# A vision tower on one core: TensorE's keep-warm products ahead of the token attention taken out

### Which function is being tuned?

```python
def reference(x, ...):            # x: (128, 3, 84, 84); 128 images, one on each partition
    # tokenizer
    pe = conv(x, conv_w, 14, 14)                   # 6 x 6 patches of 256 channels
    red = mean over each 3 x 3 window              # 4 windows
    q = _ln(red) @ la_wq
    k_, v_ = split(_ln(win) @ la_wkv)
    agg = softmax(q * scale . k_) . v_             # 8 heads, 9 patches a window
    local_out = red + agg @ la_proj_w + la_proj_b
    gk, gv = split(_ln(local_out) @ ga_wkv)
    gagg = softmax(gq * scale . gk) . gv           # class token over the 4 windows
    cls_out = cls + gagg @ ga_proj_w + ga_proj_b
    patch_out = local_out @ mod_w + mod_b
    h = concatenate([patch_out, cls_out])          # 5 tokens an image
    # attention over the 5 tokens, 16 heads, bias by relative position
    q, k, v = heads(h @ Wq + bq), heads(h @ Wk + bk), heads(h @ Wv + bv)
    h = _layernorm(h + softmax(q . k / 4 + bias) . v)
    # 8 experts, 2 for each token
    gate = softmax(h @ Wg + bg)
    expert_out = relu(h @ W1[e] + b1[e]) @ W2[e] + b2[e]
    return _layernorm(h + sum of the 2 best experts, weighted)
```

### Which lines change?

The constants of the keep-warm products, the function that issues them and its two calls are taken out. Of the schedule, `WARM` named the steps and the products of each, 36 in all, and `WARM_ATTEND` the 28 products behind the last step. Nothing else is touched.

```diff
-        WARM_BANK = 3
...
-        WARM = {50: 4, 51: 4, 52: 4, 53: 6, 54: 6, 55: 4, 57: 4, 58: 4}
-        WARM_ATTEND = 28
...
-            def keep_warm(n):
-
-                for _ in range(n):
-                    nc.tensor.matmul(psum[:, WARM_BANK, 0:P], ident[:], ident[:], start=True, stop=True)
-
             for s in range(STEPS):
...
                 for item in extras(s):
                     turn(item)
-                keep_warm(WARM.get(s, 0))
-            keep_warm(WARM_ATTEND)
```

### What did one profiled run look like?

One profiled execution on the slowest core, in us unless ns is written; L12 is line 12 of the kernel. 1 busy time (PEld: TensorE's weight loads), 2 busy tenths in 40 slices (PEclk: granted clock), 3 DMA queues, 4 the chain that ended last, 5 costly groups with the idle time before them and its releaser, 6 DMA issues.

```text
span 418.8 us, 6789 instructions
## 1 busy us (share of the span) xinstructions
PE 341.3 (81%) x2234; PEld 303.9 (73%) x2234; DVE 279.1 (67%) x598; ACT 176.5 (42%) x454; POOL 173.5 (41%) x190
## 2 busy tenths in 40 slices
PE   2998799998999899966667848969959999999600
PEld 2797789997888788844346747869948999989500
DVE  2632446866387648649978698676447999978335
ACT  2555255554556555533411200322314776765100
POOL 2332264566345545348522122413632435332073
PEclk9999899998999999998889987988969999999955
DMA  8998997230000000500230000000263377660033
GB/s 282 385 143 241 353 350 279 83 125 2 0 2 0 2 2 6 196 0 8 92 101 2 3 0 0 0 6 13 81 204 107 116 238 246 176 205 25 27 86 102
DMA packets 31158, 44.89 MB, mean 107 GB/s; under 512 B 3884, under 2 KB 25880, under 8 KB 31128
## 3 DMA queue, kind: packets, MB, share of 16 engines
q1 hardware_dynamic: 30168, 41.88, 31.3%
q0 software_dynamic: 960, 2.62, 2.1%
HBM read 34.02 MB, written 10.49 MB: 106 GB/s over the span
## 4 chain that ended last, share of the span: by engine, by line
PE 32%; issue 25%; POOL 15%; DVE 13%; SPq 8%; ACT 3%; DMA 2%; POOLq 0%; DVEq 0%; ACTq 0%
PE psum L847 12%; PE psum L776 11%; SPq L441 8%; POOL w_lo L1209 7%; PE psum L888 3%; PE psum L760 3%; PE psum L812 2%; POOL x_rows L1217 2%; POOL att_prod L1234 2%; DMA rel_rows<-in_L_attn_rel_emb_dram 2%; POOL rstd L1103 1%; POOL w_lo L1193 1%; PE psum L854 1%; ACT kv L593 1%; DVE prod L1337 1%
## 5 line engine op out<-in xcount | busy, mean ns | idle before, releaser
L1295 DVE TENSOR_TENSOR patch_lo<-psum,patch_hi 126x384 fp32r<-126x384 f32 x72 | 31.9, 485 | 55.1 <-ACT patch_hi L556 55.1
L1209 POOL TENSOR_TENSOR w_lo<-w_raw,w_hi 128x512 fp32r<-128x512 f32 x24 | 33.4, 1394 | 62.7 <-ACT w_hi L675 62.6
L776 PE MATMUL psum<-conv_hi,patch_hi 126*128 126x258 f32 x180 | 55.1, 306 | 0.0
L1113 POOL TENSOR_TENSOR redsum<-redsum,cen 128x258 f32<-128x258 f32 x32 | 24.9, 777 | 66.2 <-ACT cen L566 66.2
L776 PE MATMUL psum<-conv_hi,patch_lo 126*128 126x258 f32 x180 | 52.1, 290 | 0.0
L776 PE MATMUL psum<-conv_lo,patch_hi 126*128 126x258 f32 x180 | 51.8, 288 | 0.0
L776 PEld LDWEIGHTS psum<-conv_lo,patch_hi 126*128 126x128 f32 x180 | 35.2, 196 | 0.0
L776 PEld LDWEIGHTS psum<-conv_hi,patch_hi 126*128 126x128 f32 x180 | 35.2, 195 | 0.0
L776 PEld LDWEIGHTS psum<-conv_hi,patch_lo 126*128 126x128 f32 x180 | 35.0, 195 | 0.0
L665 ACT ACTIVATE h_f<-psum,cols 128x256 f32<-128x256 f32 x48 | 22.8, 476 | 28.5 <-PE psum L985 23.0
L1743 DVE TENSOR_TENSOR h_lo<-h_f,h_hi 128x256 fp32r<-128x256 f32 x48 | 31.6, 658 | 1.7
(11 more groups left out here) (275 smaller groups left out, 989.7 us busy)
## 6 DMA issues: line engine op xcount, KB each, us to landing
w_raw<-in_L_ffn_W_dram SPq DMA_DIRECT2D x14, 1024.0 KB, 5.4
lines<-in_x_dram SPq DMA_DIRECT2D x6, 1764.0 KB, 10.0
x_rows<-zeros SPq DMA_DIRECT2D x1, 3712.0 KB, 18.1
y_rows<-zeros SPq DMA_DIRECT2D x1, 3072.0 KB, 22.2
x_block<-x_rows SPq DMA_DIRECT2D x6, 256.0 KB, 4.0
y_rows<-y_block SPq DMA_DIRECT2D x6, 256.0 KB, 5.9
out_dram<-h SPq DMA_DIRECT2D x5, 128.0 KB, 1.8
conv_raw<-in_L_tok_conv_w_dram SPq DMA_DIRECT2D x1, 588.0 KB, 4.0
```

The costliest lines, as they stand in the source:

```text
L776: last = nc.tensor.matmul(dst, p, w, start=(m == 0), stop=(m == len(passes) - 1))
L1209: nc.gpsimd.tensor_tensor(lo(u), raw, hi(u).bitcast(F32), ALU.subtract).then_inc(pool_lo_done, 1)
L1295: V.tensor_tensor(patch_lo[0:K, t % 2, a:b, :], psum[0:K, PATCH_BANK[(2 * t + g) % 3], 0:(b - a) * P].rearrange("p (k t) -> p k t", t=P), ...
```

### How fast was the old version?

| | |
|---|---|
| median of 3 runs | 418.1 us (415.43 to 420.2) |
| profiled execution, its own time | 420.58 us |
| its span | 418.8 us |
| TensorE matmul busy | 341.3 us (81%) |
| VectorE busy | 279.1 us (67%) |
| mean granted clock of TensorE | 0.928 |
| keep-warm passes (L854) in the trace | 128, from 217.4 to 245.3 us, median 275 ns |
| idle time of TensorE ahead of the first sum of values (L888), behind VectorE | 7.15 us, up to 253.17 us |
| first ten passes of L888, and the next ten | 3.81 us, 2.32 us |

### Faster or slower?

The kernel now needs 0.9% more time.

The changed kernel took 422.26 us (421.38 to 422.86, seven runs) against 418.1 us for the kernel before (415.43 to 420.52, seven runs): a ratio of 1.009, 95% interval 1.006 to 1.0121. That is slower by 0.9%, some 3.8 us (0.009 x 418.1), with 2.5 to 5.1 us inside the interval. The two profiled executions are only 2.3 us apart (spans 418.8 and 421.1), because the profiled execution of the kernel before was longer than each of its seven runs: 420.58 us by its own time. One run of the experiments was in a slow state, 423.56 us with only the twelve earliest products kept: the median of 417.57 us given there counts it (416.84 without it), the ratio does not.

The account below looks back on a forecast made before the run. It took the chain of waits through VectorE, ScalarE and TensorE before the token attention as the bound, with TensorE late rather than full. About 4.0 - 1.7 = +2.3 us gave 420.4 us, 416.5 to 424.0 in 8 cases of 10.

Parts of the forecast that it names:

- Slower, by less than 1%: Whole kernel: 420.4 us, +2.3 us; chances 0.66 within 1%, 0.28 slower by over 1%, 0.06 faster by over 1%.
- The price of the lower clock: Patch stream's end to token attention: clock at 0.50 throughout would cost 6.5 us; somewhat over half expected, about 4.0 us.
- come back halfway: Clock expected to return during the long projections, so somewhat over half of the 6.5 us is paid.
- The output projection between them: Class token's output projection, four passes: 0.9 us more if the clock stayed low for the whole stretch.
- The gain of the removed products: Keep-warm passes ahead of three projections leave the path, ScalarE's copy still awaited: 0.87 + 0.42 + 0.42 = 1.7 us gained.
- The 28 products at the end give and cost nothing: Behind the last projection: they run while VectorE works, then a 7.1 us wait leaves the clock low anyway.
- All behind shifts with it: From the attention to the experts, everything waits for the changed stretch and shifts with it.
- The rival: Same stretch: real work keeps the clock up, only the 1.7 us of removed passes count, 416.4 us; no chance given.

Follow-up runs that it names:

- 24 late ones: Kernel before with only the 24 keep-warm products of steps 53 to 58 kept, the 12 of steps 50 to 52 and last 28 out: 417.51 us, ratio 1.0005.

### Why was the prediction nearly right, and which term was too large?

The main cause is TensorE's clock. With the keep-warm products gone, TensorE was busy for only about half of 214 to 218 us, the granted clock fell from 1.00 to 0.50, and the two Q, K, V projections that VectorE waits for (fourth patch token, class token) ran largely at the lower level: 4.94 and 4.55 us for eight passes that took 2.58 and 2.60 with the clock at 1.00. With the products inside the steps alone taken out the kernel took 421.68 us, 1.0092 of the kernel before; with the 28 at the end alone taken out, 418.05 us (1.0022). With only the twelve earliest products kept it took 417.57 us (ratio 1.0006, 0.9961 to 1.0051), and the fourth token's projection went from 4.92 back to 2.85 us though no instruction near it differed. With each step's products moved out of the gaps and ahead of the step's turns, so that the clock stayed at 1.00, it took 417.78 us (1.0015, 0.9989 to 1.004): the products count by the clock and not by filling the gaps.

Point by point:

- Slower, by less than 1%: the forecast was 420.4 us, +2.3 on 418.1, range 416.5 to 424.0. Measured were 422.26 us and a ratio of 1.009 (1.006 to 1.0121). The direction held, and so did a change within 1%; the size came out at 3.8 to 4.2 us, well over the forecast, and inside the range.
- The price of the lower clock, forecast as about 4.0 us: the size is right, and in part by luck. Against passes at full clock that follow a gap (2.85 us) the two projections lost 2.09 and 1.70 us and a turn 0.26 (0.67 against 0.41), 4.05 together. But the clock did not come back halfway. It was 0.50 from 218 to 230 us and 0.73 on average from 230 to 232, where the fourth token's projection ended (231.81), so that one was slow nearly to its end. For the class token's it was up at the start, fell, and came back toward the end (0.98, 0.50 and 0.67 from 236, 238 and 240 us). The output projection between them, which the forecast put at 0.9 us more in the worst case, lay at the full clock: 1.15 us, and 1.13 to 1.15 at the full clock elsewhere. And the forecast took the price from 2.08 against 1.03 us for four passes, a group behind a gap against one behind other passes; behind a gap they take 1.13 at the full clock.
- The gain of the removed products, forecast as 1.7 us: the step that failed. I subtracted ScalarE's gap of 0.47 us from the length of the products, 1.34 and 0.89. But passes that follow a gap take 2.85 us where those that follow other passes take 2.58, so part of the length comes back, and at the output projection there was no gain at all while the clock was up (2.05 us from the end of the fourth token's projection to its own end without products, 2.00 with them). With the products moved ahead of the turns and the clock still up, the stretch up to the attention's sums was 0.75 us shorter. 4.05 - 0.75 gives 3.3, and the two chains differ by 3.23 us. The two terms can also be counted as the forecast counted them, against passes that follow products: then the gaps did shrink by 1.69 us (0.88, 0.38 and 0.43), as forecast, and the passes grew by 4.84 (2.36, 1.95, 0.27 and 0.26), 0.8 us more than the 4.0. Either way it is the same step: the longer passes behind a gap, 0.8 to 1.0 us in all, are missing from the sum.
- The 28 products at the end give and cost nothing: not contradicted; without them alone the kernel took 418.05 us, 0 to 1.8 us more by the interval. TensorE idles for 7.1 us behind them anyway, and the clock is down when the sums begin.
- All behind shifts with it: held in the two profiles, 165.6 and 165.8 us from the first sum to the end. Over all seven profiles of these kernels that part goes from 164.3 to 166.1 us.
- The rival, that the real work keeps the clock up and the time is 416.4 us, did not come about. The real work of these steps is as thin as 0.97 us in each of two windows of 2 us, and the clock fell at the end of them.

The Trainium skill, page "TensorE: Matmul & The Clock Gate", section "What's actually happening", says that throttled is the default state and that activity releases it, with two levels only. The trace agrees with the levels: the windows read 0.50 or 1.00, with values between only where a change falls inside a window. The same section calls the moment of the change run-variable. Here too: the same four passes of the last window's local projection, behind the same instructions, took 2.08 us in one execution and 1.13 in another. By that rule the loss should differ between runs. The stretch of the two projections does differ between profiles (3.23 us over the kernel before in the changed kernel, 2.67 with the products of the steps alone taken out), but the times do not show it: the seven runs of the changed kernel lie within 1.5 us of each other, 29 runs of the kernel before within 5.8.

What stays open: 3.2 us are seen in the pair of profiles and 3.8 us (2.5 to 5.1) in the ratio. The interval holds both, and the cause of the rest stays open. Single profiles cannot settle it: up to the turn ahead of the last window's local projection, which comes before any keep-warm product, they took from 211.75 to 217.00 us.

### What carries over to other kernels?

Where engines hand tiles to each other one at a time, look at the granted clock of the stretch before judging products whose result nobody reads: here 36 of them cost about 0.75 us on the path, by the profiles, and saved about 4 us. They need not stand in the gaps: a group in an idle stretch just ahead of the long projections kept both of them at the full clock, a dozen early ones kept one, and the times of these two kernels cannot be told from that of the kernel before. The 28 that were followed by 7 us of idling gave nothing clear of noise. To price work taken out of a gap, compare the chain at the same clock with and without it, since the passes behind a gap are longer: 2.85 us for the eight here, against 2.58 behind other passes.

### What did the runs show that I had not expected?

Either group of products alone gave back the time, as far as the runs resolve it: twelve early ones 417.57 us, 24 late ones 417.51 us, all 64 of them 416.84 and 417.19 us on the same chips. The first holds the clock through one long projection and saves what products on the path cost, but the class token's projection still takes 4.54 us; the second brings the clock back for both, before the first of them begins.

Farther down, the low stretch of the clock falls on different passes of the dense expert in different executions, with the same instructions. From the first sum of values to the first of GpSimd's transfers of rows (L1217, L1216 or L1207) were 37.44 us before, 37.56 after, 37.69 with the products moved ahead and 37.67 with the 24 late ones, but 36.11, 36.13 and 36.09 without the last 28, without the 36 and with the twelve early ones. These last three are those whose sums had taken 1.2 to 1.5 us longer: behind the sums they are 2.8 us shorter (20.0 against 22.8). In the windows of the kernel without the last 28 the low stretch ends before 280 us:

```profile
276.00:278.00 2.00, 2.00 (x9) 2.00 (x9) 1.70 (x10) 1.52 (x3) 0.16 (x1) 0.50 0.00 0
278.00:280.00 2.00, 1.41 (x8) 1.15 (x7) 2.00 (x3) 0.70 (x2) 1.12 (x1) 0.82 0.00 0
280.00:282.00 2.00, 2.00 (x19) 2.00 (x19) 1.93 (x5) 0.61 (x2) 0.00 (x0) 1.00 0.00 0
```

while in the changed kernel it comes later, and ScalarE waits 9.39 us, up to 289.38 us, for hidden products (L934) that run in it:

```profile
280.00:282.00 2.00, 0.94 (x8) 0.94 (x9) 1.93 (x6) 0.00 (x0) 0.32 (x1) 1.00 0.00 0
282.00:284.00 2.00, 2.00 (x14) 2.00 (x12) 1.32 (x2) 0.00 (x0) 0.00 (x0) 0.57 0.01 4
284.00:286.00 2.00, 2.00 (x11) 2.00 (x11) 0.00 (x0) 0.00 (x0) 0.00 (x0) 0.50 0.00 0
286.00:288.00 2.00, 2.00 (x9) 2.00 (x9) 1.57 (x11) 0.00 (x0) 0.00 (x0) 0.50 0.00 0
288.00:290.00 2.00, 2.00 (x13) 2.00 (x12) 0.76 (x4) 0.62 (x1) 0.00 (x0) 0.72 0.00 0
```

TensorE is recorded as busy for all of 282 to 290 us, and the clock, which fell early in this stretch, came back only behind 288: being busy did not bring it back at once. From the first sum to the end, single profiles differ by up to 1.8 us, and such places are part of it, so a change of this size is read from the stretch that it touches, and from the median of several runs.
